# Weight merging moved into the first batch's stream, and a new set of step tables for the expert tail, in a convolution-attention, linear-attention and mixture-of-experts kernel

## The chip, the cores and the metric

One core of a Trainium2 chip runs the whole kernel. The time is the device time of one launch in microseconds (us), and the number that stands for a kernel is the median of its runs.

## What is computed

The input is four images of 128 channels by 1024 pixels (4, 128, 32, 32), in fp32. Three blocks follow each other:

```python
# 1: group norm, q/k/v over the channels, full attention over 1024 pixels, projection, residual
h = group_norm(x, gn_scale, gn_bias)
q, k, v = nin(h, Wq, bq), nin(h, Wk, bk), nin(h, Wv, bv)
w = softmax(einsum('bchw,bcHW->bhwHW', q, k) * C ** -0.5)
x = x + nin(einsum('bhwHW,bcHW->bchw', w, v), Wp, bp)
# 2: tokens; layer norm, linear attention with 4 heads of 32, residual
k = softmax(k, over the tokens); context = einsum('bhld,bhle->bhde', k, v)
t = t + einsum(context, q * 32 ** -0.5) @ W_out + b_out
# 3: layer norm, router over 8 experts, top 2, every expert 128 -> 128 -> 128 with an exact gelu
for e in range(E):
    out = out + combine[:, e:e + 1] * (gelu(tokens @ w1[e] + b1[e]) @ w2[e] + b2[e])
```

## The kernel before

Each engine's program is written out by hand as one order of work, and semaphores tie them together. The first batch has its own code (`opening_batch`, place FIRST), the second is `batch(SECOND, 1, ...)`, the third and fourth run through a loop, and then a tail of 64 expert steps follows (4 batches, 2 halves of 512 tokens, 8 experts). PSUM has four banks for small units of work (`ring`, banks 0 to 3) and four for the scores (`scores`). The tables FIRST_UNITS, SECOND_UNITS and LOOP_UNITS give each unit its bank. A unit is opened once the one before it in its bank is drained; the engine that evicts it counts `drained`.

**Precision.** A precise product is three fp32r matmuls of a high and a low part (`product3`, L1421 to L1423). ScalarE writes the high part, VectorE subtracts it from the source and writes the low part.

**Setup.** GpSimd makes the constants, TensorE runs four spare products (`keep_busy(4)`, L1451) and then the two group-norm means of batch 0. After them TensorE transposes Wv (unit wvT), multiplies it with Wp (wpv, so that v needs no projection later) and makes the output bias (bias_o); after the first biases it transposes the query columns of W_qkv (l1qT). ScalarE evicts these four (L684, L689), into the scores' banks 0 and 1 (units 4 and 5 of SETUP_UNITS). GpSimd waits for bias_o before it adds it to x (`add_bias`, L558); then it splits w1 and w2 into parts (L629, L632), prepares b2 (L636 to L638), and then takes the inverse deviations of batches 1 to 3 (`group_rstd`, L522, L524), from which VectorE makes scale and shift (`group_affine`). Then GpSimd normalises batch 1 (L543, L545, L551).

**A batch.** For each of eight tiles of 128 rows: TensorE makes two halves of scores (`score`), VectorE takes the row maximum and scales them (`row_maximum`, L1038), ScalarE exponentiates (L708), TensorE transposes eight blocks (`turn_probs`, L1436), ScalarE and VectorE write the parts (L714, L1045), and TensorE multiplies with v (`attend`). `row_maximum(i)` waits for the transposes of tile i - 2, whose buffer it takes. Between these lie the linear attention and the routing of the two batches before. In the batches after the first, VectorE runs `turn_probs` 2 and 3 and then `row_maximum` 4. TensorE then makes the logits lg0 and lg1 in banks 2 and 3, which T2a and T2b held.

**The expert tail.** At step s TensorE runs `hidden` (x w1, a product3 into one of two scores banks), then `outward` of step s - 5 (x w2, accumulated in y0 or y1), then whatever the tables TAIL_AT and END_AT place after this step: the rest of batch 3's attention, and the linear attention and routing of batches 2 and 3. ScalarE: gelu of step s (L855), high part of step s - 1 (L866), then its table work. VectorE: `weigh` (the gelu times the token's share of the expert, L1321), `lower` of step s - 1 (low part, L1330), a result (L1342) after steps 5 and 13 of a batch, then its table work. In the 16 steps of WHOLE, `outward` is one fp32 matmul (two passes, L1762) and `high` and `lower` are left out. `outward` of the last of eight experts also multiplies b2 with the shares `cb_in` (L1758), and waits for their loading there. GpSimd's table POOL_AT only orders its work: nothing but the order of the six pieces follows from it.

**The tail's tables.** m2, m3, ctx: the small products of the linear attention; o: its output (`linear_out`, L1598) and VectorE's `take_out` (L1130); st: the statistics of the second layer norm (L1076, L1080), on which GpSimd's chain (L568 to L577, w_n, then the first norm u of batch 3) hangs; w, u: their transposes; kT, exp, p: keys, their softmax and transposes; z: the transposed residual; c: the transposed shares; PV, OT: attention of batch 3.

**SyncE's queue in the tail** (`result`, L460; `load_routed`, L408 and L411; `load_shares`, L427) is in order too: a result is stored and then the next batch's residual and `cb_in` of that half are loaded. A `load_shares` is a broadcast of 1 MB. Before the last batch come, in this order: store of residual and shares of batch 3, `load_shares(3, 0)`, `(3, 1)`, `(3, 2)`, result of batch 2 half 0 with `load_routed(3, 0)`, `load_shares(3, 3)`.

## Time and profile before

| | us |
|---|---|
| median of 3 runs | 318.05 (317.77 to 320.74) |
| the profiled execution, its own time | 318.05 |
| its span, first to last instruction | 316.3 |
| TensorE busy | 297.8 (94% of the span) |
| VectorE, ScalarE, GpSimd busy | 253.9, 201.0, 154.9 |

The profiled execution's own time is 1.75 us over its span; it equals the median. The first batch takes the stretch from 0 to about 47 us, batch 1 to 90, the loop to 189, the expert tail the rest. Times of events below are us from the start of the span.

### The profile page before, as it was taken

To read this page: it belongs to the slowest core of one execution; us is meant where nothing else is said; L and a number is where in the kernel's file an instruction comes from. 1 tells how busy PE (TensorE), PEld (TensorE's weight loads), DVE (VectorE), ACT (ScalarE), POOL (GpSimd) and SP (SyncE) were. 2 spreads that over 40 slices of the span, in tenths; PEclk is the share of its full clock that TensorE was granted. 3 is DMA by queue.
4 is the path that set the end of the run, shared out by engine and by line. 5 is a ranking of instruction groups with operands and counts; after the bars stand their busy time and mean duration, and the time that the engine had idled before them with its cause. 6 is when DMAs were issued, how large, how long until landed. Compare 5 with 4: busy or idle time off the path is not lost.

```text
span 316.3 us, 5487 instructions
## 1 busy us (share of the span) xinstructions
PE 297.8 (94%) x1578; PEld 237.9 (75%) x1578; DVE 253.9 (80%) x633; ACT 201.0 (64%) x352; POOL 154.9 (49%) x358
## 2 busy tenths in 40 slices
PE   5898989989999999999999999989799998999995
PEld 4677768866878887878887897866677786668884
DVE  4599686587587789987698886998688896999994
ACT  3457474566771687663389566578478645788882
POOL 2898592059931985970785200599704049200000
PEclk9999999999999999999999999999999999999999
DMA  5901000010000021000000118395411882239801
GB/s 140 333 4 69 0 1 2 0 66 2 1 3 0 0 68 61 8 12 0 0 1 0 66 53 279 107 374 214 166 44 67 281 299 116 75 95 371 290 6 66
DMA packets 12760, 29.61 MB, mean 94 GB/s; under 512 B 2192, under 2 KB 5952, under 8 KB 10816
## 3 DMA queue, kind: packets, MB, share of 16 engines
q1 hardware_dynamic: 12448, 29.00, 26.2%
q10 hardware_dynamic: 288, 0.33, 0.3%
q8 instruction: 10, 0.16, 0.2%
q14 instruction: 14, 0.11, 0.1%
HBM read 24.73 MB, written 4.59 MB: 93 GB/s over the span
## 4 chain that ended last, share of the span: by engine, by line
PE 64%; DVE 13%; POOL 9%; ACT 5%; issue 4%; DMA 3%; SPq 1%; DVEq 0%; POOLq 0%
PE ring L1436 11%; PE ring L1421 7%; PE ring L1423 7%; PE ring L1422 7%; PE scores L1421 6%; PE scores L1423 6%; PE scores L1422 6%; POOL w_n L577 3%; PE ring L1762 3%; ACT pT_hi L714 2%; ACT prob L708 2%; POOL rstd L572 2%; POOL u L577 2%; DMA k_both<-scratch_s 2%; PE ring L1576 2%
## 5 line engine op out<-in xcount | busy, mean ns | idle before, releaser
L855 ACT ACTIVATE gel<-scores,b_c 128x512 f32<-128x512 f32 x64 | 44.0, 690 | 20.5 <-PE scores L1423 18.8
L1045 DVE TENSOR_TENSOR pT_lo<-ring,pT_hi 128x512 fp32r<-128x512 f32 x64 | 40.5, 681 | 9.9 <-ACT pT_hi L714 9.5
L708 ACT ACTIVATE prob<-prob,row_max 128x1024 f32<-128x1024 f32 x32 | 36.8, 1149 | 14.1 <-DVE prob L1038 14.1
L568 POOL TENSOR_SCALAR rstd<-lmv 128x4 f32<-128x4 f32 x16 | 4.8, 302 | 83.1 <-DVE lmv L1080 81.8
L1038 DVE TENSOR_SCALAR_CACHE_REDUCE prob<-scores 128x1024 f32<-128x1024 f32 x32 | 38.6, 1214 | 3.3 <-PE scores L1423 3.3
L714 ACT ACTIVATE pT_hi<-ring 128x512 fp32r<-128x512 f32 x64 | 34.6, 599 | 10.2 <-PE ring L1436 9.9
L1436 PE MATMUL ring<-ident,prob 128*128 128x128 f32 x256 | 33.7, 275 | 3.6 <-ACT prob L708 2.0
L1436 PEld LDWEIGHTS ring<-ident,prob 128*128 128x128 f32 x256 | 28.7, 140 | 8.6 <-ACT prob L708 3.7
L1421 PE MATMUL scores<-wT_hi,w_hi 128*128 128x512 f32 x64 | 29.6, 462 | 0.0
L1421 PE MATMUL scores<-k_both,q_hi 128*128 128x512 f32 x64 | 26.9, 421 | 1.8 <-DVE k_both L1023 1.1
L1421 PE MATMUL ring<-pT_hi,v_hi 128*128 128x512 f32 x64 | 26.6, 415 | 0.8 <-DVE pT_lo L1045 0.8
L1423 PE MATMUL scores<-k_both,q_lo 128*128 128x512 f32 x64 | 25.1, 393 | 0.0
L1423 PE MATMUL scores<-wT_hi,w_lo 128*128 128x512 f32 x64 | 25.1, 392 | 0.0
L1422 PE MATMUL scores<-wT_lo,w_hi 128*128 128x512 f32 x64 | 25.1, 392 | 0.0
L1422 PE MATMUL scores<-k_both,q_hi 128*128 128x512 f32 x64 | 25.0, 391 | 0.0
L1423 PE MATMUL ring<-pT_hi,v_lo 128*128 128x512 f32 x64 | 25.0, 391 | 0.0
L1422 PE MATMUL ring<-pT_lo,v_hi 128*128 128x512 f32 x64 | 25.0, 390 | 0.0
L599 POOL TENSOR_TENSOR t<-t,bout_row 128x128 f32<-128x128 f32 x32 | 14.0, 478 | 17.5 <-PE scores L1436 9.9
L718 ACT ACTIVATE o_s<-ring 128x512 f32<-128x512 f32 x8 | 4.8, 598 | 24.3 <-PE ring L1423 24.3
L577 POOL TENSOR_SCALAR w_n<-t,rstd 128x128 f32<-128x128 f32 x32 | 17.8, 572 | 0.9 <-POOL rstd L572 0.9
L572 POOL TENSOR_TENSOR rstd<-rstd,minus_half 128x4 f32<-128x4 f32 x16 | 17.6, 1099 | 0.0
L577 POOL TENSOR_SCALAR u<-t,rstd 128x128 f32<-128x128 f32 x32 | 16.3, 530 | 0.9 <-POOL rstd L572 0.9
(298 smaller groups left out, 778.9 us busy)
## 6 DMA issues: line engine op xcount, KB each, us to landing
pT_hi<-scratch_s SPq DMA_DIRECT2D x8, 1024.0 KB, 6.2
prob<-scratch_s SPq DMA_DIRECT2D x4, 1024.0 KB, 7.8
k_both<-scratch_s SPq DMA_DIRECT2D x3, 1024.0 KB, 5.3
z_in<-scratch_z SPq DMA_DIRECT2D x8, 256.0 KB, 3.3
out_dram<-out_s SPq DMA_DIRECT2D x8, 256.0 KB, 2.2
xb<-in_x_dram SPq DMA_DIRECT2D x3, 512.0 KB, 3.2
scratch_z<-out_s SPq DMA_DIRECT2D x2, 512.0 KB, 2.8
k_both<-scratch_s SPq DMA_DIRECT2D x4, 256.0 KB, 4.9
```

The source lines that it names most:

```text
L572: pool.tensor_tensor(std[:, tiles], std[:, tiles], minus_half[:, tiles], ALU.pow).then_inc(ln_small[n], 1)
L577: last = pool.tensor_scalar(dst[:, j, :], src[:, j, :], neg[:, j:j + 1], std[:, j:j + 1], ALU.add, ALU.mult)
L599: last = pool.tensor_tensor(tiles_piece(t2, n), tiles_piece(t1, n), tiles_piece(bout_b, n), ALU.add)
L708: act.activation(prob[:, i % 2, :], prob[:, i % 2, :], ACT.Exp, bias=row_max[:, i:i + 1], scale=-1.0, accum_out=row_sum[:, 0, i:i + 1]).th ...
L714: act.activation(tile_group(pT_hi, n, i), as_tiles(ps(place, unit)), ACT.Copy).then_inc(p_hi_made, 1)
L855: act.activation(half(gel, s % 2), scores[:, s % 2, :], ACT.Gelu, bias=b1_c[:, s % E:s % E + 1]).then_inc(e_gelu, 1)
L1038: dve.tensor_scalar(prob[:, i % 2, :], scores[:, 2 * (i % 2):2 * (i % 2) + 2, :].rearrange("p a t -> p (a t)"), -SCALE, None, ALU.mult, AL ...
L1045: dve.tensor_tensor(tile_group(pT_lo, n, i), as_tiles(ps(place, unit)), tile_group(pT_hi, n, i).bitcast(FP32), ALU.subtract).then_inc(drai ...
L1421: pe.matmul(dst, lh, rh, start=start, stop=False)
L1422: pe.matmul(dst, lh, rl, start=False, stop=False)
L1423: return pe.matmul(dst, ll, rh, start=False, stop=stop)
L1436: last = pe.transpose(dst[0:t.shape[-1], j * step:j * step + rows], t, ident[0:rows, 0:rows])
```

## The change

It changes five things. (1) The four setup units move out of SETUP into FIRST, behind the q and k projections; VectorE evicts them instead of ScalarE, GpSimd waits for the moved bias_o; `keep_busy(4)` runs after the two means instead of ahead of them. (2) VectorE's `group_stats` of batches 1 and 2 move later in the first batch; `row_maximum` 4 goes ahead of `group_variance` there, and ahead of `turn_probs` 2 and 3 in all later batches. (3) The tables: PV 1 to 0, o 2 to 0, st 2 to 0, z 21 to 17, c 23 to 24 in TAIL_AT; m2 25 to 26, m3 27 to 28, rC 38 to 39 in END_AT; POOL_AT keeps its order. (4) WHOLE keeps 16 steps, of which five are others: 18, 19, 20, 28, 30 leave it and 12, 15, 26, 31, 36 enter. (5) The product with b2 opens y0 and y1 (expert 0) instead of coming with expert 7.

```diff
--- before.py
+++ after.py
@@ -40,7 +40,7 @@
 GN_EPS, LN_EPS = 1e-6, 1e-5
-SETUP_UNITS = dict(gn_mean=0, gn_var=1, bias_qk=2, wvT=4, wpv=5, bias_o=4, l1qT=5)
+SETUP_UNITS = dict(gn_mean=0, gn_var=1, bias_qk=2)
 ATTENTION = dict(
     qk=["q0", "k0", "k1", "q1"], v=["v0", "v1"], xT=["xT0", "xT1"],
     T=[[f"T{i}a", f"T{i}b"] for i in range(TILES)],
@@ -49,7 +49,7 @@
 ROUTING = dict(o=["o0", "o1"], w=["w0", "w1"], lg=["lg0", "lg1"], z=["z0", "z1"], c=["c0", "c1"])
-FIRST_UNITS = dict(q0=3, k0=0, k1=1, q1=2, v0=3, v1=0, T0a=1, T0b=2,
+FIRST_UNITS = dict(q0=3, k0=0, k1=1, q1=2, wvT=3, wpv=0, bias_o=1, v0=2, v1=3, T0a=0, T0b=1, l1qT=2,
                    rowsT=3, T1a=0, T1b=1, xT0=2, xT1=3, T2a=3, T2b=1, gn_mean=2, T3a=3, T3b=2, gn_var=1,
                    PV0=2, T4a=3, T4b=0, T5a=1, T5b=2, OT0=3)
 SECOND_UNITS = dict(T6a=0, T6b=1, q0=2, T7a=3, T7b=0, k0=1, k1=2, q1=3, PV1=0, OT1=0, v0=1, v1=2, T0a=3,
@@ -70,16 +70,16 @@
              + ROUTING["z"] + ROUTING["c"])
-TAIL_AT = dict(m3=0, PV=1, o=2, st=2, OT=5, OTst=6, w0=9, w1=9, lg=12, u0=14, u1=14, lT=16, rA=17, kT=20, exp=20, rB=20, ks=23, z=21, p=21, rC=20, g=23, c=23)
-END_AT = dict(ctx=24, m2=25, m3=27, o=29, st=29, w0=36, w1=36, lg=37, lT=38, rA=38, exp=38, rB=38, rC=38, z=41, c=41)
+TAIL_AT = dict(m3=0, PV=0, o=0, st=0, OT=5, OTst=6, w0=9, w1=9, lg=12, u0=14, u1=14, lT=16, rA=17, kT=20, exp=20, rB=20, ks=23, z=17, p=21, rC=20, g=23, c=24)
+END_AT = dict(ctx=24, m2=26, m3=28, o=29, st=29, w0=36, w1=36, lg=37, lT=38, rA=38, exp=38, rB=38, rC=39, z=41, c=41)
 PIECES = 8
 LAG, HELD, RING = 5, 8, 6
-POOL_AT = dict(n2=2, n1=5, nr=12, ab=21, n2e=32, nre=38)
-
-
-WHOLE = frozenset((4, 6, 16, 18, 19, 20, 22, 28, 29, 30, 33, 34, 35, 37, 38, 40))
+POOL_AT = dict(n2=0, n1=5, nr=10, ab=18, n2e=31, nre=38)
+
+
+WHOLE = frozenset((4, 6, 12, 15, 16, 22, 26, 29, 31, 33, 34, 35, 36, 37, 38, 40))
 def splits_through(step):
@@ -620,7 +620,7 @@
             pool.memset(comb[:, 0, :], 0.0)
             pool.memset(b2_parts[:, :].bitcast(FP32), 0.0)
             pool.memset(cb_in[:, :, :].bitcast(FP32), 0.0).then_inc(mask_made, 1)
-            wait_drained(pool, SETUP, "bias_o")
+            wait_drained(pool, FIRST, "bias_o")
             add_bias(0)
             for n, (name, raw, hi, lo) in enumerate((("w1", w1_raw, w1_hi, w1_lo),
                                                     ("w2", w2_raw, w2_hi, w2_lo))):
@@ -678,16 +678,6 @@
                 for n in range(HALVES):
                     act.wait_ge(ld_x0b if n else ld_x[0], 16)
                     act.activation(half(h_hi, n), half(xb, n), ACT.Copy).then_inc(h_hi_made, 1)
-
-            def take(unit, dst):
-                wait_filled(act, SETUP, unit)
-                act.activation(dst, tile(ps(SETUP, unit), 0), ACT.Copy).then_inc(drained[SETUP.bank(unit)], 1)
-
-            def output_bias():
-
-                wait_filled(act, SETUP, "bias_o")
-                act.activation(bias_o, ps(SETUP, "bias_o")[:, 0:1], ACT.Identity, bias=bp_c
-                               ).then_inc(drained[SETUP.bank("bias_o")], 1)
             def project(place, unit, hi, bias):
                 if place is FIRST:
@@ -835,11 +825,6 @@
                 turn_probs(after_place, 6)
             split_first()
-            take("wvT", wvT[:, :])
-            take("wpv", wpv[:, :])
-            act.wait_ge(ld_w["cols"], 64)
-            output_bias()
-            take("l1qT", l1qT[:, :])
             opening_batch(FIRST, SECOND, 0)
             batch(SECOND, loop_place(2), 1, 0, None)
             with act.Fori(2, B - 1) as b:
@@ -999,8 +984,18 @@
             group_variance(SETUP, 0, 1)
             first_weights()
+            def merge_weights():
+
+                wait_filled(dve, FIRST, "wpv")
+                dve.tensor_copy(wpv[:, :], tile(ps(FIRST, "wpv"), 0)).then_inc(drained[FIRST.bank("wpv")], 1)
+                wait_filled(dve, FIRST, "bias_o")
+                dve.tensor_tensor(bias_o, ps(FIRST, "bias_o")[:, 0:1], bp_c, ALU.add
+                                  ).then_inc(drained[FIRST.bank("bias_o")], 1)
+
             def setup_rest():
+                wait_filled(dve, FIRST, "l1qT")
+                dve.tensor_copy(l1qT[:, :], tile(ps(FIRST, "l1qT"), 0)).then_inc(drained[FIRST.bank("l1qT")], 1)
                 wait_filled(dve, FIRST, "rowsT")
                 dve.tensor_copy(b1_c[:, :], ps(FIRST, "rowsT")[:, E:2 * E])
                 dve.tensor_copy(router_top[:, 0:E], ps(FIRST, "rowsT")[:, 0:E])
@@ -1204,13 +1199,15 @@
             def opening_batch(place, b):
                 project(place, b, "q0", q_hi, q_lo, bq_c)
-                group_stats(1)
                 project(place, b, "k0", k_hi, k_lo, bk_c)
                 project(place, b, "k1", k_hi, k_lo, bk_c)
-                group_stats(2)
+                take(place, "wvT", wvT[:, :])
+                group_stats(1)
                 project(place, b, "q1", q_hi, q_lo, bq_c)
                 row_maximum(place, b, 0)
+                merge_weights()
                 row_maximum(place, b, 1)
+                group_stats(2)
                 project_v(place, b)
                 turn_probs(place, b, 0)
                 row_maximum(place, b, 2)
@@ -1222,8 +1219,8 @@
                 turn_probs(place, b, 2)
                 group_deviation(place, 1, B - 1)
                 turn_probs(place, b, 3)
+                row_maximum(place, b, 4)
                 group_variance(place, 1, B - 1)
-                row_maximum(place, b, 4)
                 invert_sums(b, 0)
                 group_affine(2, 1, B - 1)
                 weights_again()
@@ -1270,9 +1267,9 @@
                 if lc is not None:
                     turn_normed(place, "w", 0, w_halves(wT_hi, lc), w_halves(wT_lo, lc), w_hi_made, lc)
                     turn_normed(place, "w", 1, w_halves(wT_hi, lc), w_halves(wT_lo, lc), w_hi_made, lc)
+                row_maximum(place, b, 4)
                 turn_probs(place, b, 2)
                 turn_probs(place, b, 3)
-                row_maximum(place, b, 4)
                 if lc is not None:
                     route_less()
                 row_maximum(place, b, 5)
@@ -1448,30 +1445,13 @@
                 for _ in range(products):
-                    pe.matmul(scores[:, 0, 0:C], group_mean[:, :], ident[:, :], start=True, stop=True)
-
-            def merge_values():
-
-                pe.wait_ge(ld_w["wv"], 16)
-                turn(SETUP, "wvT", [wv_s[:, :]])
-                keep_busy(1)
-                wait_drained(pe, SETUP, "wvT")
-                pe.wait_ge(ld_w["wp"], 16)
-                small(SETUP, "wpv", C, wvT[:, :], wp_s[:, :])
-                pe.wait_ge(ld_w["cols"], 64)
-                small(SETUP, "bias_o", 1, wp_s[:, :], bv_c)
-
-            def turn_query_weights():
-                pe.wait_ge(ld_w["qkv"], 16)
-                turn(SETUP, "l1qT", [wqkv_s[:, 0:C]])
+                    pe.matmul(scores[:, 3, 0:C], group_mean[:, :], ident[:, :], start=True, stop=True)
             pe.wait_ge(const_made, 1)
-            keep_busy(4)
             group_means(SETUP, 0, 0, 1)
             keep_busy(1)
             group_variances(SETUP, 0, 0, 1)
-            merge_values()
-            keep_busy(1)
+            keep_busy(4)
             def first_biases():
                 dst = open_unit(SETUP, "bias_qk")
@@ -1634,21 +1614,27 @@
             def opening_batch(place, b):
                 project(place, b, "q0", wq_hi, wq_lo)
                 first_biases()
-                turn_query_weights()
                 project(place, b, "k0", wk_hi, wk_lo)
                 project(place, b, "k1", wk_hi, wk_lo)
                 project(place, b, "q1", wq_hi, wq_lo)
+                pe.wait_ge(ld_w["wv"], 16)
+                turn(place, "wvT", [wv_s[:, :]])
                 for unit in ("q0", "k0"):
                     wait_drained(pe, place, unit)
                 score(b, 0, lambda: wait_drained(pe, place, "k1"))
-                wait_drained(pe, SETUP, "bias_o")
-                wait_drained(pe, SETUP, "l1qT")
+                wait_drained(pe, place, "wvT")
+                pe.wait_ge(ld_w["wp"], 16)
+                small(place, "wpv", C, wvT[:, :], wp_s[:, :])
+                pe.wait_ge(ld_w["cols"], 64)
+                small(place, "bias_o", 1, wp_s[:, :], bv_c)
                 score(b, 1)
-                wait_drained(pe, SETUP, "wpv")
+                wait_drained(pe, place, "wpv")
                 pe.wait_ge(h_f_made, 1)
                 project_v(place)
                 turn_probs(place, b, 0)
                 score(b, 2)
+                pe.wait_ge(ld_w["qkv"], 16)
+                turn(place, "l1qT", [wqkv_s[:, 0:C]])
                 pe.wait_ge(ld_w["rows8"], 32)
                 turn(place, "rowsT", [rows8[:, 0, :], rows8[:, 1, :]], rows=E, step=E)
                 turn_probs(place, b, 1)
@@ -1753,17 +1739,16 @@
                 dst = ps(place, f"y{h}")
                 if e == 0:
                     open_unit(place, f"y{h}")
-                if e == E - 1:
                     pe.wait_ge(c_loaded[h], m * 32 + 32)
-                    pe.matmul(dst, b2_parts[:, :], cb_in[:, h, :], start=False, stop=False)
+                    pe.matmul(dst, b2_parts[:, :], cb_in[:, h, :], start=True, stop=False)
                 step = m * (2 * E) + s
                 if step in WHOLE:
                     pe.wait_ge(e_mul, step + 1)
-                    last = pe.matmul(dst, tile(w2_s, e), hs_ring[step % RING], start=e == 0, stop=e == E - 1)
+                    last = pe.matmul(dst, tile(w2_s, e), hs_ring[step % RING], start=False, stop=e == E - 1)
                 else:
                     wait_low(pe, step)
                     last = product3(dst, (tile(w2_hi, e), tile(w2_lo, e)), (hs_hi[step % HELD], hs_lo[step % HELD]),
-                                    start=e == 0, stop=e == E - 1)
+                                    start=False, stop=e == E - 1)
                 last.then_inc(e_y, 1)
             def experts(m, between):
```

## Rows read from the trace of the kernel before

**Rows 1.** The page: the engines' busy time, and the granted clock in 40 slices.

```profile
PE 297.8 (94%) x1578; PEld 237.9 (75%) x1578; DVE 253.9 (80%) x633; ACT 201.0 (64%) x352; POOL 154.9 (49%) x358
...
PEclk9999999999999999999999999999999999999999
```

**Rows 2.** Waits of TensorE: us in total, times, longest us.

```profile
PE ring L1436 <- POOL u L577: 2.4, 1, 2.4
...
PE scores L1436 <- POOL w_n L577: 1.8, 2, 1.0
```

**Rows 3.** Timeline of the opening, TensorE: start us, us, instruction [idle before <-releaser].

```profile
9.46 0.77 PE L1490 MATMUL ring<-h_hi,wq_hi 128*128 128x512 f32 x1
...
13.12 0.44 PE L1421 MATMUL ring<-h_hi,wk_hi 128*128 128x512 f32 x1
```

**Rows 4.** Timeline of the opening, VectorE and ScalarE.

```profile
12.97 0.75 DVE L1023 SCALAR_TENSOR_TENSOR q_lo<-ring,bias_first,q_hi 128x512 fp32r<-128x512 f32 x1 [0.97 <-ACT q_hi L697]
13.64 1.28 DVE L921 BATCH_NORM_STATS2 gst<-gel 128x6 f32<-128x512 f32 x2
...
18.26 1.22 DVE L1038 TENSOR_SCALAR_CACHE_REDUCE prob<-scores 128x1024 f32<-128x1024 f32 x1
...
43.00 1.15 ACT L708 ACTIVATE prob<-prob,row_max 128x1024 f32<-128x1024 f32 x1
```

**Rows 5.** Timeline of the opening, GpSimd.

```profile
15.71 2.84 POOL L558 TENSOR_SCALAR xb<-xb,cols 128x128 f32<-128x128 f32 x8
...
33.61 0.20 POOL L522 TENSOR_SCALAR gsum<-gsum 128x3 f32<-128x3 f32 x1 [2.74 <-DVE gsum L942]
...
35.70 0.30 POOL L528 COPY affine<-gmul 128x1 f32<-128x1 f32 x1 [0.93 <-DVE gadd L950]
```

**Rows 6.** Timeline of the loop, around tiles 2 and 3, TensorE and VectorE.

```profile
118.34 2.48 DVE L1045 TENSOR_TENSOR pT_lo<-ring,pT_hi 128x512 fp32r<-128x512 f32 x4 [0.66 <-ACT pT_hi L714]
...
119.17 0.50 PE L1612 MATMUL ring<-wT_hi,router_two 128*128 x1
```

**Rows 7.** Timeline of the tail's first steps, TensorE, VectorE and GpSimd.

```profile
195.17 2.05 PE L1598 MATMUL ring<-m,uT 128*128 128x128 f32 x16
...
197.85 1.28 DVE L1130 TENSOR_TENSOR t<-ring,t 128x512 f32<-128x512 f32 x2
...
202.54 0.38 DVE L1080 BATCH_NORM_AGGREGATE lmv<-lst 128x2 f32<-128x6 f32 x4
...
205.91 5.47 POOL L577 TENSOR_SCALAR w_n<-t,rstd 128x128 f32<-128x128 f32 x8 [0.22 <-POOL rstd L572]
...
223.13 0.65 PE L1436 MATMUL ring<-ident,u 128*128 128x128 f32 x4 [2.39 <-POOL u L577]
```

**Rows 8.** Timeline around steps 20 to 23, ScalarE, TensorE and VectorE.

```profile
236.15 1.04 PE L1436 MATMUL scores<-ident,t 128*128 128x128 f32 x8
...
236.39 0.68 ACT L739 ACTIVATE p<-ring,kst 128x512 f32<-128x512 f32 x1
...
237.02 1.04 PE L1436 MATMUL ring<-ident,p 128*128 128x128 f32 x8
...
244.33 0.27 DVE L1110 COPY gT_s<-ring 128x128 f32<-128x128 f32 x1
```

**Rows 9.** Chain that ended last, one fp32 product of the tail: start us, us, what.

```profile
235.45 0.86 PE ring L1762 x2
```

**Rows 10.** Timeline of step 29, VectorE.

```profile
254.42 1.28 DVE L1130 TENSOR_TENSOR t<-ring,t 128x512 f32<-128x512 f32 x2
```

**Rows 11.** Timeline of steps 52 and 53, TensorE, and SyncE's issues before them.

```profile
287.27 0.92 SPq L411 DMA_DIRECT2D cb_in<-scratch_c  x2
...
292.96 0.40 PE L1758 MATMUL ring<-cb_in,b_parts 128*128 128x512 f32 x1
...
294.57 0.39 PE L1421 MATMUL ring<-h_hi,w_hi 128*128 128x512 f32 x1
```

**Rows 12.** The tile view of cb_in, 286 to 290 us: from issue to landing.

```profile
DMA to landing us min/median/max: 8.0/8.4/8.8
```

## The prediction

> **What bounds the kernel now.** I read the page first, then TensorE's waits, then the chain that ended last, then the timelines of the places that the change touches. TensorE is busy for 94% of the span [rows 1], so all its idle time is 316.3 - 297.8 = 18.5 us, and only what lies in that, or makes more of it, can move the time. The two largest waits outside the start are for GpSimd in the expert tail: 2.4 us for u, 1.8 us for w_n [rows 2]. From about 224 to 264 and from 268 to 312 us TensorE works without a gap. There a moved product is worth nothing, and only a new wait counts. So I take five places one after the other and follow for each who is late before and after. The working is made against the profiled execution (span 316.3, its own time 318.05, the same as the median).
>
> **1. The opening.** Removed ahead of q: four spare products, the transposition of Wv and the merges, and four evictions on ScalarE; after q0 also the transposition l1qT. VectorE's q_lo at 12.97 waited 0.97 us for q_hi [rows 4], which stood behind l1qT; I expect it 0.5 us earlier. From q_lo to row maximum 0 VectorE had 5.3 us of work (12.97 to 18.26), with two pairs of statistics of 1.28 us each; now it has one pair, and one eviction more (0.27 us, the price of a 128x128 copy in [rows 8]). So row maximum 0 comes at about 17.2, 1.05 us earlier. But nothing leaves VectorE: the second pair follows after row maximum 1, and wpv, bias_o and l1qT add 0.27 + 0.16 + 0.25 us. By row maximum 3 the lead is gone (29.4 against 29.2), and the exponential 3 stands where it stood, because ScalarE was late by as much. Then row maximum 4 (1.15 us) goes ahead of the variance. The inverse deviations on GpSimd, which began at 33.61 after an idle 2.74 us [rows 5], begin 1.15 us later, VectorE waits for them in `group_affine` instead of finding them ready, and row maxima 5 and 6 slip by 1.3 and 0.75 us. Exponential 6 starts at 43.65 instead of 43.11, the end of T5's parts, behind which it stood [rows 4]; exponential 7 and T7 slip with it. Batch 1's normalisation on GpSimd slips by 1.35 us from 35.70 [rows 5]; TensorE then needs it at 46.5 for q0, and T7 can't start before 47.8 in any case, so this is covered. add_bias starts at about 18.8 instead of 15.71 [rows 5]; it delays GpSimd's splitting by 3.1 us, and the idle 2.74 plus the 1.15 us of the later variance cover 3.9. **Term: +0.5 us**; the ends are -1.05 (the lead at row maximum 0 is kept) and +1.35 (all that GpSimd slips).
>
> A place for the clock. The granted clock reads full from the first slice [rows 1], but q0's 512-column matmul at 9.46 has a record of 0.77 us and the one at 13.12 one of 0.44 [rows 3], a step of 0.43 and of 0.23 us, which are the 1.2 and the 2.4 GHz level. Ahead of the rise TensorE had worked since 3.09 with short gaps. The Trainium skill (TensorE: Matmul & The Clock Gate, What's actually happening) says that the default state is the throttled one and that activity releases it. By that rule, four products less at the start could put the rise off; the rival below prices it.
>
> **2. The later batches.** Row maximum 4 now fills VectorE's idle 0.66 us ahead of T2's low parts [rows 6] and pushes them by 0.4 us (from 118.34 to 118.75; it starts at 117.6 after the w parts). T2a and T2b hold the banks of lg0 and lg1, and lg0 started at 119.17, just after T2a was drained at 118.96 [rows 6]. It now waits until 119.4. What row maximum 4 feeds, exponential 4, stands behind turn_u on ScalarE anyway, and VectorE then waits for the router's lT as before. In batch 1 the gap is 1.8 us and holds the whole row maximum: nothing. **Term: 2 x 0.2 = +0.4 us**, ends 0 and 2 x 0.5.
>
> **3. Steps 0 to 14.** m3 waits as before for the first broadcast share, so linear_out starts at 195.17 again [rows 7]. Its output was taken at 197.85, after three products of steps 1 and 2 on VectorE, and the second statistics ended at 202.9 [rows 7]. Now take_out follows linear_out directly: 196.15 and 197.1, the first statistics end at 198.95 (before: 200.35), the second at 201.5. GpSimd's chain hangs on these: w_n starts at 204.55 instead of 205.91 and ends at 210.1; the first norm of batch 3 follows at once, since its statistics are ready at 209.5 and 211.4 (they come 1 us later than before, and still in time). u is ready 1.36 us earlier. TensorE pays with an idle 0.85 us before linear_out, since hidden(2) no longer fills it, but gets back the wait for w_n (0.83 us) and reaches u with 0.9 us still to wait. **Term: -1.4 us**, ends -2.4 (the whole wait [rows 2]) and 0.
>
> **4. Steps 14 to 36.** Every WHOLE product costs 0.86 us [rows 9] against 0.68 for three matmuls of 0.23 (seven of them take 1.61 us, 292.96 to 294.57 [rows 11]), and about 0.1 for the change of kind (a first record after an fp32 product is 0.50 [rows 6] against 0.39 [rows 11]): 0.27. Sixteen stay sixteen. Up to step 28 there is one less (-0.27), and the b2 product of y1 of batch 0 (0.23) falls into the wait for u (-0.23). z filled TensorE's wait between the keys and p: 236.15, then p at 237.02 [rows 8], while the key exponentials ran until 237.07 [rows 8]. With z at step 17, p waits some 0.25 us, hidden(23) 0.15 for gelu(21), which stands behind two table loads, and the gathering 0.15 for p's eviction, now behind high(20): +0.55. At step 29, lower(28) is new on VectorE between weigh(29) and take_out at 254.42 [rows 10]: it takes 0.6 us, and GpSimd's w_n with it is 0.6 us later. TensorE already waits there (1.8 us [rows 2]), so this is paid in full. c at step 24 puts cb_in of batch 1 half 1 at about 252.5, where y1 now asks for it at 252.4: a wait inside the cover of w_n, free. **Term: +0.7 us**, ends -0.9 and +2.
>
> **5. Steps 36 to 64.** Here the moved b2 product has its price. Before, y0 of batch 3 asked for `cb_in` at step 60. Now it asks at step 53, whose outward started at 294.57 [rows 11]. Its loads were issued from 287.27 on [rows 11] and landed after 8.0 to 8.8 us [rows 12], since three broadcasts of 1 MB stood in the queue ahead of them: at 296.1. The shares of batch 3, on which these broadcasts wait, are turned by VectorE at 279.8 as before: rC ends 0.6 us later, weigh(39) is 1.4 earlier. So TensorE stands until 296.1, whatever it gains or loses from step 36 on (one WHOLE more, 0.27, and 0.33 for c behind rC, are inside). After it all is bound by TensorE. **Term: 296.1 - 294.57 = +1.5 us**, ends +0.4 and +3.
>
> A rule for this. The Trainium skill (DMA: Bandwidth & Descriptors, Anatomy of one DMA) fits a DMA as 2.0 us plus bytes over 436 GB/s. By it, the 3 MB of shares and 0.5 MB of result and residual, from 283.5 on, are through at 293.9, and the term is the 0.6 us of the two inner delays. The row [rows 12] has 296.1, and the sum goes by the row.
>
> The moved POOL_AT entries change no order: zero.
>
> **Sum:** 0.5 + 0.4 - 1.4 + 0.7 + 1.5 = +1.7; 318.05 + 1.7 = 319.8 us, which is 0.5% and thus no change that can be told (about 1%, 3.2 us, can be).
>
> **Rivals.**
> A: `cb_in` lands in time for step 53, because the broadcasts start earlier or pass faster. For it: the landing depends on when the broadcasts start, and c isn't on TensorE's path. Against: [rows 12]. Time: term 5 is 0.6: 318.9.
> B: ScalarE, not VectorE, leads the opening, and its lead of 1.05 us is kept; lg0 isn't delayed; and u gives all of its 2.4. Terms -1.05, 0, -2.4, -0.5, +0.6: 314.7, faster by 1%. Against: VectorE has more to do, and GpSimd's chain bounds u.
> C, slower: `cb_in` of batch 1 half 1, issued only after c at step 24, lands late at step 29. It stands ahead of linear_out, so everything behind slips. It was issued at 246.6 and would now be at 248.7. If it takes the 8.0 to 8.8 us of [rows 12] it lands at 257.1 instead of 252.4, +4.7: 324.5. It decides from a landing time of about 4.5 us, where take_out starts to slip. Against: no broadcast is ahead of it.
> D, slower: the step of 0.43 us lasts beyond 13.1, since TensorE did less before. Twelve matmuls (k1, q1, score 0) by 0.2 are 2.4 us, of which 1.4 is cover under VectorE: +1.0 on term 1: 320.8.
>
> **Chances.** The forecast 0.5, A 0.15, B 0.12, C 0.08, D 0.08, none of these 0.07. Faster by over 1%: B's half and a little of A, 0.1. Slower by over 1% (from 321.3): C, a third of D and the upper tail of the forecast, 0.18. Within: 0.72. The range holds the ends of terms 1, 4 and 5 added as independent errors of 1 us each, and reaches to A and D: 316.4 to 322.2.
>
> **What shows each step.** 1: row maximum 0 at 17.2, exponential 6 at 43.6. 2: row maximum 4 before T2's parts, lg0 some 0.2 us after T3. 3: w_n starts 1.3 us earlier against linear_out, and the wait for u falls to about 1 us. 4: a new wait before p; the wait for w_n grows to about 2.4 us. 5: a wait of 1 to 1.5 us for a DMA before the product with b2 in step 53, and none in step 61. The forecast is wrong if the opening up to T7 moves by over 1 us, if a wait for `cb_in` of over 1 us comes at step 29, or if step 53 has none.

## The result, and the profile after

The kernel after took 323.6 us (median of 4 runs, 322.27 to 324.42) against 317.92 us for the kernel before beside it: ratio 1.0153, 95% interval 1.0108 to 1.0199. The forecast was 319.8 us (316.4 to 322.2), no change that can be told. It missed: the change costs 1.5% (about 3.4 to 6.3 us by the interval), and the time lies above the range. The profiled execution of after has an own time of 323.33 us and a span of 321.6. Against the profile of before (316.3) the difference to be explained is 5.3 us, of which the prediction has 1.7.

The first rows of the page of after, which answer to [rows 1]: busy time by engine, and the granted clock.

```profile
PE 298.4 (93%) x1574; PEld 237.3 (74%) x1574; DVE 255.3 (79%) x637; ACT 200.2 (62%) x348; POOL 155.7 (48%) x358
...
PEclk9999999999999999999999999999999999999999
```

TensorE has 0.6 us more work and the rest, 4.7 us, is waiting. The first thing to do with two traces of nearly the same program is to take the same instruction in both and read how far the second is behind:

| the same instruction | before | after | behind by | gained or lost in the stage | predicted |
|---|---|---|---|---|---|
| row maximum 0 of batch 1 | 54.65 | 55.64 | 0.99 | +1.0 | +0.5 |
| `hidden` of step 0 | 188.75 | 190.41 | 1.66 | +0.7 | +0.4 |
| `hidden` of step 15 | 223.54 | 225.40 | 1.86 | +0.2 | -1.4 |
| `hidden` of step 37 | 267.14 | 270.60 | 3.46 | +1.6 | +0.7 |
| the last instruction | 316.3 | 321.6 | 5.3 | +1.8 | +1.5 |

Every stage is off to the same side, and the third one most. TensorE's waits in after, beside [rows 2]:

```profile
PE ring L1427 <- DVE gmv L912: 5.6, 1, 5.6
PE ring L1433 <- POOL u L577: 2.0, 1, 2.0
...
PE scores L1433 <- POOL w_n L577: 1.4, 1, 1.4
PE ring L1743 <- DMA cb_in<-scratch_c: 1.1, 1, 1.1
PE ring L1578 <- DVE m L1105: 1.1, 1, 1.1
...
PE ring L1433 <- ACT p L729: 1.0, 1, 1.0
PE ring L1592 <- DVE pT_lo L1040: 0.8, 2, 0.4
```

The first, 5.6 us, is the wait at the start. It replaces one of 3.1 us, after which TensorE ran its spare products before the same means, and is none of the loss. The wait for u, of which the prediction took 1.4 us away, is still there with 2.0. New are the waits for m, for p, for the low parts ahead of lg0 (twice 0.4), and for `cb_in` in step 53, the one that the prediction named. GpSimd's side of it, the timeline from 206 to 225 us, answers to [rows 7]:

```profile
206.71 6.16 POOL L577 TENSOR_SCALAR w_n<-t,rstd 128x128 f32<-128x128 f32 x8 [0.22 <-POOL rstd L572]
...
217.16 7.78 POOL L577 TENSOR_SCALAR u<-t,rstd 128x128 f32<-128x128 f32 x8 [0.22 <-POOL rstd L572]
```

The start of w_n did come earlier: 0.8 us after that of before, in a kernel that is here 1.66 us behind. But it takes 6.16 us instead of 5.47. The eight instructions (pieces) for u took 5.88 us in before (217.20 to 223.08) and take 7.78 now. The gain is lost inside GpSimd's own instructions. What VectorE does beside the second piece of u, from its timeline around 220 us:

```profile
218.85 0.77 DVE L1327 TENSOR_TENSOR q_lo<-hw,q_hi 128x512 fp32r<-128x512 f32 x1
219.55 0.68 DVE L1318 TENSOR_TENSOR hs<-gel,pT_hi 128x512 f32<-128x512 f32 x1
220.15 0.68 DVE L1327 TENSOR_TENSOR q_lo<-hw,q_hi 128x512 fp32r<-128x512 f32 x1
```

Three instructions back to back, each with two sources in SBUF, and the piece of u beside them, at 219.08, takes 1.91 us. The next piece, which starts at 220.99 in a pause of VectorE, takes 0.44. The tile view of u shows the spread (min, median, max in ns):

```profile
L577 POOL TENSOR_SCALAR u<-t,rstd x8: 441/657/1925, 217.2 to 224.5; 128x128 f32<-128x128 f32 x8
```

So there are three theories for the experiments. S (sum): the parts cost what the table shows stage by stage, and add up. L (lock): a GpSimd instruction stands while VectorE reads two SBUF sources, so that u is ready when VectorE pauses and not when it could be. C (clock): the runs of the kernel before scatter over 3 us (317.77 to 320.74), while their order of work is the same, so a part of the loss may be a lower TensorE clock behind waits. The rivals are the terms of the prediction.

### The profile page after: what moved, and what is told of

Same layout as the page of the kernel before. It is cut to its first block, busy times and chain, and to the rows that moved or that the text cites. A ratio compares the mean times of both kernels' runs of the same rounds, so it can differ in the third digit from the quotient of the medians.

```text
span 321.6 us, 5478 instructions
## 1 busy us (share of the span) xinstructions
PE 298.4 (93%) x1574; PEld 237.3 (74%) x1574; DVE 255.3 (79%) x637; ACT 200.2 (62%) x348; POOL 155.7 (48%) x358
## 4 chain that ended last, share of the span: by engine, by line
PE 52%; DVE 20%; POOL 9%; issue 6%; DMA 5%; ACT 4%; SPq 1%; DVEq 0%; POOLq 0%; ACTq 0%
PE ring L1433 10%; PE ring L1418 6%; PE ring L1420 6%; PE ring L1419 6%; PE scores L1418 5%; PE scores L1420 5%; PE scores L1419 4%; DVE prob L1033 4%; POOL w_n L577 3%; DVE pT_lo L1040 3%; POOL u L577 2%; DMA cb_in<-scratch_c 2%; POOL rstd L572 2%; PE ring L1578 2%; PE ring L1556 2%
## 5 line engine op out<-in xcount | busy, mean ns | idle before, releaser
L1418 PE MATMUL scores<-wT_hi,w_hi 128*128 128x512 f32 x64 | 30.4, 475 | 0.0
L599 POOL TENSOR_TENSOR t<-t,bout_row 128x128 f32<-128x128 f32 x32 | 15.3, 518 | 11.7 <-PE ring L1433 8.3
L577 POOL TENSOR_SCALAR u<-t,rstd 128x128 f32<-128x128 f32 x32 | 18.1, 585 | 0.9 <-POOL rstd L572 0.9
```

What stands on the lines that cost most here:

```text
L577: last = pool.tensor_scalar(dst[:, j, :], src[:, j, :], neg[:, j:j + 1], std[:, j:j + 1], ALU.add, ALU.mult)
L599: last = pool.tensor_tensor(tiles_piece(t2, n), tiles_piece(t1, n), tiles_piece(bout_b, n), ALU.add)
L1418: pe.matmul(dst, lh, rh, start=start, stop=False)
```

## The experiments

Sixteen kernels. Ratios are to runs of the kernel before on the same chip, with 95% intervals. "Behind" compares the same instruction in two profiles, as above. "Theory 1", "2" and "3" inside an expectation are its own; S, L and C are those above.

**The four parts, one at a time.** Each is the kernel before with one part of the change. The opening is the whole of it (TensorE's, VectorE's, ScalarE's and GpSimd's first batch):

```
 x_open     the parts of the diff in SETUP_UNITS, FIRST_UNITS and opening_batch, all else as before
 x_rowmax   batch():  +row_maximum(place, b, 4)  ahead of turn_probs 2 and 3
 x_tables   TAIL_AT, END_AT, POOL_AT of after
 x_b2first  outward():  the b2 product at e == 0, start=True
```

> The kernel before with only the opening of after (the four setup units behind q and k, VectorE's statistics and row maximum 4 in after's order). Theory 1, the profile of after read stage by stage: the first batch alone loses 1.0 us by batch 1's first row maximum, the later batches and the tail then run as before, so about +1.0 us (319.0). Theory 2, the prediction: +0.5 us. Theory 3, later stages have slack that swallows it: 0. In its profile k1 and q1 must show the slow 0.43 us step until about 15.5 if theory 1's cause (the clock's record rises later) holds.

> The kernel before with only row maximum 4 ahead of the transposed probabilities 2 and 3 in batches 1 to 3. Theory 1 (profile of after): +0.4 us at tile 4 of each of the two loop batches, batch 1 gains 0.2, so about +0.7 us, with TensorE waits for T2's low parts and for lg0. Theory 2 (the prediction): 0.2 us each, +0.4. Theory 3: the 0.4 us steps in after came from the shifted opening, so 0.

> The kernel before with only the three step tables of the tail (TAIL_AT, END_AT, POOL_AT). Theory 1: w_n starts 0.8 to 1.3 us earlier, but u is ready no earlier, because GpSimd's pieces are held up by VectorE's instructions with two SBUF sources, which run back to back there; u's wait stays about 2 us, a wait of about 1 us for p comes in, and 0.6 more at step 29: about +1 to +1.5 us in all. Theory 2 (the prediction): u is ready 1.36 us earlier and its wait falls to 1 us: steps 0 to 14 gain 1.4, the rest loses 0.8 to 1.3: -0.6 to -0.1.

> The kernel before with only the b2 product moved to expert 0. Theory 1: TensorE waits 1 to 1.5 us for the loaded shares in step 53 and nowhere else: +1.0 to +1.5 us. Theory 2: in the kernel before the shares land in time for step 53, and the wait in after comes from something else that this change delayed: 0. Theory 3: the other b2 products fall into waits and give 0.2 to 0.5 back: +0.6 to +1.0.

Measured: opening 1.001 (0.9983 to 1.0037); row maximum 1.0017 (0.9994 to 1.004), 0.68 us behind at the end of its profile, in two steps of 0.39 in the two loop batches; tables 1.0066 (1.0031 to 1.01), 2.1 us behind; b2 product 1.0124 (1.0091 to 1.0156), 3.8 us between the medians and 4.8 behind in its profile. The first speaks against theory S for the opening: no cost can be told, and its profile has row maximum 0 of batch 1 0.12 us ahead of before; the interval alone would still hold 1.0 us. For the row maximum S holds (0.7), for the tables L (TensorE waits 0.9 and 2.0 us for the two halves of u). The b2 product is dearer than all three theories of its expectation. TensorE in x_b2first at step 53:

```profile
297.80 0.76 PE L1757 MATMUL ring<-cb_in,b_parts 128*128 128x512 f32 x1 [2.24 <-DMA cb_in<-scratch_c]
298.37 0.63 PE L1421 MATMUL ring<-h_hi,w_hi 128*128 128x512 f32 x1
298.79 0.63 PE L1422 MATMUL ring<-h_lo,w_hi 128*128 128x512 f32 x1
...
300.50 0.63 PE L1423 MATMUL scores<-wT_hi,w_lo 128*128 128x512 f32 x1
300.93 0.47 PE L1421 MATMUL ring<-h_hi,w_hi 128*128 128x512 f32 x1
301.24 0.39 PE L1422 MATMUL ring<-h_lo,w_hi 128*128 128x512 f32 x1
```

Read the distance of the starts: 0.43 us (1.2 GHz) up to 300.93, and 0.23 (2.4 GHz) from 301.24 on. The wait of 2.24 us is followed by about 3 us at the lower clock, which adds 1.5 us. The 2.08 us wait for u in the same profile is followed by such a stretch too. That is theory C; this profile is 1.1 us behind before already when the second stretch begins.

**The clock, over all runs of the kernel before** (92, beside the experiments), by the mean granted clock of the run:

| mean granted clock | runs | time, median of each of the four sets, us |
|---|---|---|
| 1.000 | 28 | 317.6 to 318.2 |
| 0.992 to 0.995 | 54 | 319.2 to 319.6 (at 0.995) |
| 0.987 and 0.988 | 10 | 320.3 to 321.0 |

Some 70% of the runs carry about 1.5 us of lower clock, a few of them twice that. The profile of before reads 1.000 too. After has 14 of 21 runs at 1.000, with a median of 322.85: at full clock the change costs 4.6 to 5.3 us (against 317.6 to 318.2), so the clock is not what made it slower.

**The other parts.**

```
 x_whole   WHOLE of after
 x_out     TAIL_AT: PV=0, o=0, st=0; POOL_AT: n2=0
 x_later   TAIL_AT: z=17, c=24; END_AT: m2=26, m3=28, rC=39; POOL_AT of after but n2
 x_b2fill  x_b2first, and at m == 3, h == 0 ahead of its wait:
+                        for _ in range(6):
+                            pe.matmul(scores[:, 3, :], tile(w1_hi, 0), w_of(m, h)[0], start=True, stop=True)
```

> The kernel before with only the other set of 16 WHOLE steps. Theory 1 (the prediction's terms): one WHOLE product less before step 28 (-0.27), one more after it (+0.27), low part of step 28 ahead of take_out at step 29 (+0.6); and steps 12 and 15 without a low part give VectorE, and with it GpSimd's u, 0.7 us: together -0.5 to +0.3 us, no change that can be told. Theory 2: the parts tried so far (opening 0, row maximum +0.5, tables +2.1, b2 +3.8) add up to more than the whole change costs, and the WHOLE steps are what gains the difference: -1 to -1.5 us.

> The kernel before with only PV, o and st at step 0 of the tail. Theory 1 (GpSimd and VectorE can't run side by side where VectorE reads two SBUF sources): w_n starts 0.8 us or more earlier, but GpSimd's eight pieces of u then run beside VectorE's weigh and lower back to back and take 7 us or more instead of 5.9, the waits for w_n and u are together 2.5 us or more (before 3.2), and the time is 0 to +0.3 us. Theory 2 (the prediction's term): u is ready 1.36 us earlier, u's wait is about 1 us, -1.4 us.

> The kernel before with only the later table moves (z to 17, c to 24, m2, m3 and rC of the last batch one step later each, POOL_AT). Theory 1: these are what x_tables loses, +1.2 us at steps 17 to 23 (z has no cover at step 17 and p waits), +0.5 at step 41 for the shares, in all +1.7 to +2.0 us. Theory 2 (the prediction): +0.55 at steps 17 to 23, 0.33 at step 41: +0.9. Theory 3: the loss in x_tables hangs on the moved linear_out, 0.

> The kernel with only the b2 product moved (x_b2first), and six products of 512 columns into a free bank ahead of its wait in step 53, which fill 1.4 us of the 2.2 us in which TensorE stood there. Theory 1: in x_b2first the wait cost 2.2 us and the lower clock behind it (steps of 0.43 us from 298.4 to 300.9) another 1.5 us; with the wait broken up the clock stays up, the time falls by 1 to 1.5 us against x_b2first, to a ratio of about 1.008 of before. Theory 2: the lower records behind the wait have another cause: the time is x_b2first's, 1.012, or more.

x_whole: 1.0061 (1.003 to 1.0092), 1.2 us behind at the end of a profile at full clock. Neither theory: the new set costs, it doesn't gain. 0.5 us of it appears at step 23, where the gathering (the product of the transposed p with u, L1576) waits for ScalarE, which now also writes high parts in steps 18 to 20:

```profile
240.72 0.38 PE L1436 MATMUL scores<-ident,comb 128*128 128x128 f32 x2
241.74 1.47 PE L1576 MATMUL ring<-p1T,u 128*128 128x128 f32 x11 [0.65 <-ACT p1T L746]
```

The other 0.7 come by step 37, behind the low part of step 28 (the wait for w_n is 1.5 us instead of 0.96); that one was predicted, with 0.6.

x_out: 1.0034 (1.0006 to 1.0062), 0.43 us behind. Theory L, and the plainest evidence against term 3. w_n starts 1.2 us earlier than before (204.74) and takes 6.16, u starts 2.0 us earlier and takes 8.29:

```profile
204.74 6.16 POOL L577 TENSOR_SCALAR w_n<-t,rstd 128x128 f32<-128x128 f32 x8 [0.22 <-POOL rstd L572]
215.19 8.29 POOL L577 TENSOR_SCALAR u<-t,rstd 128x128 f32<-128x128 f32 x8 [0.22 <-POOL rstd L572]
```

u ends at 223.5, against 223.1 before. In x_later, whose order up to step 16 is that of before, u ran from 214.32 to 222.36: two executions of the same order differ by 2.9 us in the start of u and by 0.7 in its end. So a start can also move by itself, and 2.0 us of gain in it is within this scatter; that it doesn't carry over to the end is what all these profiles share.

x_later: 1.0041 (1.0014 to 1.0067), 1.9 us behind, but its profile has seven matmuls at the lower clock behind u. Its moves are read better in x_tables, which has none there. The residual's transposes at step 17:

```profile
228.99 0.60 PE L1436 MATMUL scores<-ident,t 128*128 128x128 f32 x4
229.95 0.66 PE L1436 MATMUL scores<-ident,t 128*128 128x128 f32 x4 [0.37 <-DVE rt L1163]
...
238.59 1.30 PE L1436 MATMUL ring<-ident,p 128*128 128x128 f32 x8 [0.32 <-ACT p L739]
```

`hidden` of step 17 is 0.44 us behind there, of step 18 1.82: z costs 1.38 us (0.86 of work, 0.37 of waiting for a bank that the routing still holds, and 0.15 around it). Its leaving step 21 gives back 0.13 only (3.49 us from `hidden` 21 to `hidden` 22 instead of 3.62): the 0.86 of work that is gone gives way to a gap ahead of p, and p's transposes take 1.05 us behind it instead of 0.79. So z costs some 1.25 us where 0.55 had been predicted for the stretch.

x_b2fill: 1.0088 (1.0061 to 1.0115), against 1.0124 (1.0091 to 1.0156) without the spare products. The intervals overlap, but the profiles and the clocks side with theory C: from `hidden` of step 53 to the end x_b2fill takes 25.5 us, x_b2first 26.4 and before 22.4, and a mean granted clock of 0.989 is read in 1 of its 10 runs against 3 of 4. That one run is the profiled one, which has a long stretch at the lower clock behind its wait for u. In it TensorE waits 1.44 us more behind the spare products, and the steps after it are 0.33 and 0.23 us:

```profile
297.72 1.52 PE L1758 MATMUL scores<-wT_hi,w_hi 128*128 128x512 f32 x6
300.68 0.50 PE L1760 MATMUL ring<-cb_in,b_parts 128*128 128x512 f32 x1 [1.44 <-DMA cb_in<-scratch_c]
301.01 0.39 PE L1421 MATMUL ring<-h_hi,w_hi 128*128 128x512 f32 x1
301.24 0.39 PE L1422 MATMUL ring<-h_lo,w_hi 128*128 128x512 f32 x1
```

**Causes taken away.**

```
 x_onesource   steps 7 to 14:
-                dve.tensor_tensor(hs_ring, gel, share, ALU.mult)              (weigh)
+                dve.tensor_scalar(hs_ring, gel, 0.125, None, ALU.mult, ALU.min, accum_out=spare)
-                dve.tensor_tensor(hs_lo, hs_ring, hs_hi, ALU.subtract)        (lower)
+                dve.tensor_scalar(hs_lo, hs_ring, 0.0001, None, ALU.mult, ALU.min, accum_out=spare)
 x_b2early     x_b2first, and in SyncE's queue, instead of in load_routed(3, 0):
+            sp.wait_ge(c_stored, 32 * (B + 1))
+            ...
+            sp.wait_ge(e_y, 2 * (2 * E) + E)
+            ...
+            load_cb(B - 1, 0)
             load_shares(3, 0)
 x_ufill       before, and between turn_u(TAIL, la, 0) and (TAIL, la, 1) on TensorE:
+                    pe.wait_ge(e_gelu, 14)
+                    for _ in range(6):
+                        pe.matmul(scores[:, 1, :], tile(w1_hi, 0), w_of(0, 0)[0], start=True, stop=True)
 a_nob2        after, with the b2 product back at e == E - 1
```

> The kernel before, in which VectorE's weigh and lower of steps 7 to 14 read one SBUF source instead of two (a product with a constant and a minimum into a spare column); the shares and the low parts of these eight steps are left out. VectorE runs as many instructions on as many elements. Theory 1: a GpSimd piece of 0.44 us is held up only while VectorE reads two SBUF sources. Then the eight pieces of u take about 3.6 us together (before 5.9), none over 0.6 us beside these instructions, the wait for u falls from 2.4 us to 0 to 0.5, and the time falls by 2 us or more in a run at full clock. Theory 2: VectorE's activity as such, or the start of GpSimd's chain, sets u: u takes 5.5 us or more and the wait stays at 2 us.

> x_b2first, with the loading of cb_in for batch 3, half 0 ahead of the three broadcasts of 1 MB in SyncE's queue instead of behind them. Theory 1: the landing behind the broadcasts (8 to 9 us) is the whole price of the moved product: cb_in lands 2 to 3 us after its issue, no wait in step 53, no lower clock behind it, ratio 0.998 to 1.002 of before. Theory 2: the moved product costs by itself too (it stands ahead of the first expert's product in every half): ratio 1.003 or more though no wait shows.

> The kernel before, with six spare products of 512 columns (1.36 us) on TensorE ahead of its wait for the second half of u in the tail. Theory 1: the runs of the kernel before lie in groups by their mean granted clock (1.000: about 318.0 us; 0.995: 319.5; 0.987: 320.7), because the 2 us wait for u is often followed by a stretch at 1.2 GHz; with the wait broken up this stretch goes, most runs read 0.999 or 1.000, and the median falls by 1 to 1.3 us, ratio 0.996. Theory 2: the stretch hangs on something else, or the spare products only delay u's transposition: ratio 1.000 to 1.004.

> The kernel after with only the b2 product put back to expert 7. Theory 1, the costs add up: opening 0, row maximum 0.7, tables 1.8, WHOLE 1.2, b2 1.6 in the profile of after (the 1.1 us wait and what surrounds it): about 321.3 us at full clock, 1.6 less than after, and 3.3 over before. Theory 2, they overlap: without the moved product the other delays reach the end less, 319 to 320.

x_onesource: 0.9847 (0.9805 to 0.989), 3.3 us ahead of before at full clock. It leaves out the shares and the low parts of eight steps, so it doesn't compute the layer; it is there for the cause alone. u takes 3.46 us and TensorE doesn't wait for it. The tile view of u, with VectorE's timeline beside it, where it works as long as before:

```profile
L579 POOL TENSOR_SCALAR u<-t,rstd x8: 447/451/453, 214.1 to 217.1; 128x128 f32<-128x128 f32 x8
```

```profile
214.68 0.68 DVE L1337 TENSOR_SCALAR_CACHE_REDUCE h_lo<-h_f 128x512 fp32r<-128x512 f32 x1
...
215.29 0.68 DVE L1324 TENSOR_SCALAR_CACHE_REDUCE hw<-gel 128x512 f32<-128x512 f32 x1
...
215.90 0.68 DVE L1337 TENSOR_SCALAR_CACHE_REDUCE q_lo<-hw 128x512 fp32r<-128x512 f32 x1
```

All eight pieces take 0.45 us: it isn't VectorE's activity that holds GpSimd, but its second SBUF source. The Trainium skill (SBUF — State Buffer, Who interferes with whom) says that a VectorE instruction with two SBUF inputs contends with a GpSimd instruction that reads SBUF, since the second input comes through a read interface that both use, and one with a single input outside the two-port modes doesn't. The trace agrees: 1.91 us beside the first kind, 0.45 beside the second.

x_b2early: 1.0001 (0.9971 to 1.0032). `cb_in` of batch 3, half 0 lands 1.8 to 2.1 us after its issue, and nothing waits for it. The product costs nothing that can be told in its new place; its price is the place of its load in the queue.

x_ufill: 0.9976 (0.9957 to 0.9995). All 12 runs read 0.998 or more, where 18 of the 23 of before beside them read 0.995 or less. The median gains 0.8 us and not 1.3: at full clock it is about 0.7 us slower than before (318.35 against 317.6). Theory C, with a price for the remedy.

a_nob2: 1.0111 (1.0065 to 1.0158). All four runs have the lower clock in them (three at 0.995, median 322.96); the runs of before at 0.995 beside it have 319.23, so it costs 3.7 us. The profiles of the parts alone end -0.2 (opening), +0.7, +2.1 (tables) and +1.2 us (x_whole) from before, 3.8 together. In total they add up, as theory S has it, but only as far as four runs tell (the interval is 2.1 to 5.0 us), and not place by place: the opening is 1.2 us behind in the profile of a_nob2 and 0.1 ahead alone.

**What was still open.**

```
 x_relief4    WHOLE of before, and 9, 10, 11, 12
 x_relief6    WHOLE of before, and 8 to 13
 a_early      after, with the loading of x_b2early
 x_openbusy   x_open, and keep_busy(4) ahead of group_means(SETUP, 0, 0, 1)
```

> The kernel before with four more WHOLE steps, 9 to 12: each costs TensorE 0.27 us more and takes one instruction with two SBUF sources (0.68 us) from VectorE inside the window in which GpSimd makes w_n and u. Theory 1 (the lock sets the waits): GpSimd is done 2.7 us earlier, TensorE comes 1.1 us later, the 2 us wait for u goes down to nearly nothing and with it the stretch at 1.2 GHz that often follows: profile 1 to 2 us shorter, median ratio 0.992 to 0.996. Theory 2 (TensorE's work counts, the waits stay): +1.1 us, ratio 1.003.

> The same with six more WHOLE steps, 8 to 13: TensorE +1.6 us, GpSimd up to 4 us earlier. Theory 1: the waits of 3.2 us are gone, more can't be gained, so this is as good as x_relief4 or up to 0.5 us worse: ratio 0.993 to 0.997. Theory 2: +1.6 us, 1.005.

> The kernel after with the loading of cb_in for batch 3, half 0 ahead of the three broadcasts. Theory 1: the landing is all that the moved product costs in after: no wait in step 53, 1.4 to 1.6 us less than after, ratio to before 1.010 to 1.012. Theory 2: part of after's loss is the product in its new place: 0 to 0.7 us less than after.

> The opening of after alone (x_open) with four spare products put back ahead of the means, the four behind them kept. Theory 1: with work from 3.1 us on the clock's record rises by 13.1 as in before, batch 1's first row maximum stands 0 to 0.5 us earlier than in before, ratio 0.998 to 1.001. Theory 2: the moment of the rise doesn't hang on these products (it was 11, 13.1 and 15.5 us in profiles of the same opening): the steps of 0.43 us last until anywhere between 11 and 15.5 again, and where they last until 15.5 the first row maximum of batch 1 is 1 us late.

x_relief4: 0.9928 (0.9897 to 0.996); the wait for u is 1.0 us. x_relief6: 0.9894 (0.9861 to 0.9927), 315.5 us, the fastest kernel of this study that computes everything, 1.1% below before, and better than x_relief4 where "no better" was expected. Against the runs of before at full clock (317.57) it gains 2.1 us; the rest is the lower clock that it avoids. Its TensorE has 1.7 us more work, its tail has no wait for u and only 1.0 us for w_n, and all its runs read a clock of 0.998 or more:

```profile
205.44 4.87 POOL L577 TENSOR_SCALAR w_n<-t,rstd 128x128 f32<-128x128 f32 x8 [0.22 <-POOL rstd L572]
214.26 5.02 POOL L577 TENSOR_SCALAR u<-t,rstd 128x128 f32<-128x128 f32 x8 [0.22 <-POOL rstd L572]
```

Less two-source work in the window moves the end of u, an earlier start doesn't: x_later and x_relief6 start u at the same moment (214.32 and 214.26), and it ends at 222.36 in the one and at 219.28 in the other.

a_early: 1.0112 (1.0064 to 1.0159). At full clock (two runs) it is 4.0 us over before (321.57 against 317.57), and 1.3 us under after (322.85); its profile ends 1.7 us ahead of after's. The late load costs 1.3 to 1.7 us in after, and what is left for the product is too small to tell.

x_openbusy: 1.0009 (0.9982 to 1.0037), theory 2 of its expectation: the spare products ahead of the means don't set the rise of the clock. With after's opening the steps of 0.43 us lasted until 10.6 us in the profiles of x_open and x_openbusy, with row maximum 0 of batch 1 0.1 and 0.5 us ahead of before, and until 15.5 in those of after, a_nob2 and a_early, with it 1.0 to 1.3 us behind. With before's opening they lasted until 10.6 (x_b2first), 13 (before) and 15.5 (x_relief6), and it was never more than 0.3 behind. TensorE in after, where k1 and q1 run at the lower clock, beside [rows 3]:

```profile
12.96 0.63 PE L1418 MATMUL ring<-h_hi,wk_hi 128*128 128x512 f32 x1
...
15.09 0.63 PE L1420 MATMUL ring<-h_hi,wq_lo 128*128 128x512 f32 x1
...
15.91 0.39 PE L1419 MATMUL scores<-k_both,q_hi 128*128 128x512 f32 x1
```

So a late rise comes with either opening, and the new one has lost the cover for it. What sets the moment isn't settled: with after's opening it was late in the three profiles with the rest of after and early in the two without, which is too few to tell chance from cause.

## Why the prediction was wrong

The profiles differ by 5.3 us where 1.7 had been forecast: 3.6 us too little, and every term came out above its forecast.

**Term 3 is the step that failed, as a mechanism** (-1.4 predicted, +0.2 measured, 1.6 us of the error). "u is ready 1.36 us earlier" took u's end as its start plus a fixed duration. GpSimd's time isn't fixed: `weigh` and `lower` start 0.60 us apart where they run back to back, 1.2 us of two-source reading in a step that takes TensorE 6 x 0.23 = 1.38 us, so in this window VectorE leaves little room, and none while it catches up. An earlier start meets more of VectorE's instructions (x_out), fewer of them let u end sooner (x_relief6), and with none u takes 3.46 us (x_onesource). Before showed it already: w_n's 5.47 us for eight pieces [rows 7] against 2.84 us for eight such pieces of add_bias [rows 5]. A smaller miss stands ahead of it: linear_out was to start at 195.17 again, and in after it waited 1.06 us for m and started at 197.21, 0.4 us more than the kernel was behind.

**Term 4** (+0.7, measured +1.6). The waits for p and for w_n were rightly named. The wait for p is 1.0 us, not 0.25, and the parts alone don't have it (0.32 in x_tables, none in x_whole). The rows of after show what the two make together:

```profile
231.68 5.20 POOL L599 TENSOR_TENSOR t<-t,bout_row 128x128 f32<-128x128 f32 x8 [3.38 <-PE scores L1433]
...
235.62 0.94 DVE L1327 TENSOR_TENSOR q_lo<-hs,q_hi 128x512 fp32r<-128x512 f32 x1
236.49 0.94 DVE L1318 TENSOR_TENSOR h_f<-gel,prob 128x512 f32<-128x512 f32 x1
...
239.45 0.69 ACT L729 ACTIVATE p<-ring,kst 128x512 f32<-128x512 f32 x1 [1.52 <-DVE kst L1095]
```

GpSimd's addition of the output bias (L599) waits for z. With z at step 17 it runs from 231.68 on, beside `weigh` and `lower`, where in before and x_whole it came behind the key maxima; VectorE's instructions then take 0.94 us instead of 0.69. The low parts of steps 18 to 20, which left WHOLE, stand in the same place. So VectorE comes late to the key maxima, on which the exponentials and p hang. The lock costs VectorE too, and the prediction had no term for it. Each part alone had another miss, which after doesn't show: the bank that z waits for (0.37 us, x_tables) and the gathering's wait for ScalarE (0.65 us in x_whole, where 0.15 stood). The set was counted ("sixteen stay sixteen"), not followed per step on VectorE and ScalarE.

**Term 5** (+1.5, measured +1.8). The mechanism, the step and the absence of other such waits were right, and a_early puts the load at 1.3 to 1.7 us. The landing at a fixed 296.1 was wrong: the loads slip with the kernel, `cb_in` was issued from 291.49 on instead of 287.27 and landed after 6.2 to 7.5 us, and TensorE reached the product 3.9 us late too. That the wait is of the expected size is in part luck: two slips of about 4 us cancel. The rest is c at step 41 (0.6 at once, 0.5 of it kept, 0.33 allowed). The rule that the prediction took from the Trainium skill (DMA: Bandwidth & Descriptors, Anatomy of one DMA), by which the shares were there at 293.9 and the term was 0.6, loses to the rows: in x_b2first, 1.1 us behind before, TensorE had the shares at 297.8.

**Term 2** (+0.4, measured +0.7, with a gain of 0.2 in batch 1 in it that x_open has too). "It now waits until 119.4" gave lg0 a slack of 0.2 us after T2a's eviction. That was the time that the release needs to arrive; VectorE's 0.4 us went through whole, in both batches (x_rowmax: 0.39 each).

**Term 1** (+0.5, measured +1.0 in the profile and 0 in the median of x_open). Rival D, given 0.08, is what the profile of after shows; its price of +1.0 on the term was too high by 0.5. The order of events was right where the clock rose early: row maximum 0 at 16.94 in x_open, 17.2 predicted. But the lead lasted to row maximum 4 (0.7 us ahead; the prediction had it gone by row maximum 3), and row maximum 5 was 0.55 us late instead of 1.3, so batch 1 lost nothing.

Rivals A, B and C didn't come: the shares were late in step 53, u kept its wait, and no load was waited for at step 29.

## What to carry over

Ahead of a sum in which GpSimd's start moves, count the VectorE instructions with two SBUF sources in its window. If they fill it, only taking some of them away moves the end, and a dearer TensorE product that saves one can pay (0.27 us against 0.68). Count GpSimd's instructions against VectorE in the same way. When a load is moved towards its use, move its issue too, or price it behind what stands in the queue. Compare runs at the same mean granted clock before believing half a per cent, and count a wait of 2 us of TensorE as up to 3.5.

## What was not expected of the hardware

A wait of TensorE of 2.0 to 2.4 us may or may not be followed by a stretch at 1.2 GHz. A stretch followed after 2.24 and 2.08 us (x_b2first), 2.19 (x_open, for w_n), 2.09 (x_b2fill), 2.08 (x_openbusy), 2.02 (x_later) and 2.01 (a_nob2), and lasted 1.7 to 4.3 us; none followed after 2.39 (before), 2.08 (x_rowmax and x_b2early) and 2.0 (after, a_early, x_tables, x_out and x_whole). Between the groups of runs a stretch is worth about 1.5 us, and one can be hidden: in x_open it ended ahead of the wait for u and swallowed it. The Trainium skill (TensorE: Matmul & The Clock Gate, HAM oscillation — how this bites in real kernels) tells of a kernel in which each wait for a load throttles the clock again, so that the next work starts at the lower level; the traces here agree in 7 of 15 waits of this length.
